# A state's matmul in two fp32r passes instead of one fp32 matmul

### What is the reference?

```python
delta_h = jnp.einsum('bclh,bclhp,bclhn->bchpn', decay_to_end, x_dt, B_exp)

def step(states, inp):
    cd, dh = inp
    return (cd[:, :, None, None] * states + dh, states)
...
y_inter = jnp.einsum('bcihn,bchpn->bcihp', C_exp, all_states)
y_inter = y_inter * (decay_from_start[..., None] * SSD_SCALE)
return (y_intra + y_inter).reshape(Bsz, T, H, P)
...
x = x + s * g
```

### What was edited?

The fp32 matmul of `ct` (C, 64 rows used, 64 rows zero) with `state` becomes two fp32r matmuls. `c_pair` holds the high part of C in rows 0 to 63 and its low part in rows 64 to 127; `s_pair` holds the high part of the state in both halves; `s_low` holds the low part of the state in the upper half and zeros in the lower one. ScalarE makes the high parts, VectorE the low ones. GpSimd clears `s_low` once at the start, and it makes the decayed state (`decay_state`) at another place in its order: behind the gated y of the chunk before, ahead of the next chunk's inputs.

```diff
+        c_pair = sb("c_pair", [P, T], F32R)
+        s_pair, s_low = sb("s_pair", [P, J - 1, DI], F32R), sb("s_low", [P, J - 1, DI], F32R)
...
-        WHEN = {"cum": [4], "taps": [2, 3, 3, 4, 4, 5], "xc": [5, 7], "spread": [32, 32, 33, 33], "decay": [6], "stats": [12],
+        WHEN = {"c_high": [11], "c_low": [10], "cum": [4], "taps": [2, 3, 3, 4, 4, 5], "xc": [5, 7], "spread": [32, 32, 33, 33], "decay": [6], "stats": [12],
...
-        CONSTANTS = 10
+        CONSTANTS = 11
+
+        STATE_LAG = 3
...
             pool.memset(state[:, :, :], 0.0).then_inc(s_const, 1)
-            pool.wait_ge(s_const, 8)
+            pool.memset(s_low[:, :, :].bitcast(F32), 0.0).then_inc(s_const, 1)
+            pool.wait_ge(s_const, 9)
...
+                def decay_state(j):
+
+                    grown_ready.wait(pool, b)
+                    state_ready.wait(pool, b, j - 1)
+                    pool.tensor_tensor(state_d[:, j - 1, :].rearrange("p (h n) -> p h n", h=H),
+                                       state[0:N, j - 1, :].rearrange("p (h n) -> p h n", h=H),
+                                       grown[0:N, 1, j, :].unsqueeze(2).to_broadcast([N, H, HP]), ALU.mult)\
+                        .then_inc(stated_ready.sem, 1)
...
                     yield SLOT["y"][j] + 1
-                    if 0 < j < J - 1:
-
-                        grown_ready.wait(pool, b)
-                        state_ready.wait(pool, b, j - 1)
-                        pool.tensor_tensor(state_d[:, j - 1, :].rearrange("p (h n) -> p h n", h=H),
...
                     if j + 2 < J:
+                        if j + 1 < J - 1:
+                            decay_state(j + 1)
                         yield from chunk_inputs(j + 2)
...
+                yield WHEN["c_high"][0]
+                ct_ready.wait(act, b)
+                filled["y"].wait_previous(act, b)
+                act.activation(c_pair[0:N, :], ct[0:N, :], ACT.Copy).then_inc(c_high_ready.sem, 1)
+
+                def state_high(j):
+
+                    state_ready.wait(act, b, j)
+                    filled["y"].wait_previous(act, b, j + 1)
+                    act.activation(s_pair[0:N, j, :], state[0:N, j, :], ACT.Copy)
+                    act.activation(s_pair[N:2 * N, j, :], state[0:N, j, :], ACT.Copy).then_inc(s_pair_ready.sem, 1)
...
+                    if j + 1 < J:
+                        yield SLOT["y"][j] + STATE_LAG
+                        state_high(j)
...
+                def state_low(j):
+
+                    s_pair_ready.wait(dve, b, j)
+                    filled["y"].wait_previous(dve, b, j + 1)
+                    dve.tensor_tensor(s_low[0:N, j, :], state[0:N, j, :], s_pair[0:N, j, :].bitcast(F32), ALU.subtract)\
+                        .then_inc(s_low_ready.sem, 1)
...
+                yield WHEN["c_low"][0]
+                c_high_ready.wait(dve, b)
+                filled["y"].wait_previous(dve, b)
+                dve.tensor_tensor(c_pair[N:2 * N, :], ct[0:N, :], c_pair[0:N, :].bitcast(F32), ALU.subtract)\
+                    .then_inc(c_pair_ready.sem, 1)
...
+                    if j + 1 < J:
+                        yield SLOT["y"][j] + 2
+                        state_low(j)
...
                     if j:
-                        state_ready.wait(pe, b, j - 1)
-                        last = pe.matmul(ps[:, DI:2 * DI], ct[:, t], state[:, j - 1, :], start=True, stop=True)
+                        c_pair_ready.wait(pe, b)
+                        s_low_ready.wait(pe, b, j - 1)
+                        pe.matmul(ps[:, DI:2 * DI], c_pair[:, t], s_low[:, j - 1, :], start=True, stop=False)
+                        last = pe.matmul(ps[:, DI:2 * DI], c_pair[:, t], s_pair[:, j - 1, :], start=False, stop=True)
```

More of the change, by code:

```diff
@@ L275, in build @@
         stated_ready, state_ready = signal("state_decayed", J), signal("state_ready", J)
+        c_high_ready, c_pair_ready = signal("c_high_part_ready", 1), signal("c_low_part_ready", 1)
+        s_pair_ready, s_low_ready = signal("state_high_parts_ready", J - 1), signal("state_low_part_ready", J - 1)
         s_kept = signal("s_kept", J)
@@ L529, in scan @@
                     yield SLOT["y"][j] + 1
-                    if 0 < j < J - 1:
-                        grown_ready.wait(pool, b)
-                        state_ready.wait(pool, b, j - 1)
-                        pool.tensor_tensor(state_d[:, j - 1, :].rearrange("p (h n) -> p h n", h=H),
-                                           state[0:N, j - 1, :].rearrange("p (h n) -> p h n", h=H),
-                                           grown[0:N, 1, j, :].unsqueeze(2).to_broadcast([N, H, HP]), ALU.mult)\
-                            .then_inc(stated_ready.sem, 1)
                     y_ready.wait(pool, b, j)
@@ L575, in _ @@
                       grown_ready, decay_ready, affexp_ready, cw_kept, ss_ready, ygt_ready,
-                      u_read, shared_high_ready, gate_ready):
+                      u_read, shared_high_ready, gate_ready, c_high_ready, s_pair_ready):
                 s.start(act)
@@ L752, in _ @@
                       top8_ready, replaced_ready, route_step, smask_ready, xdt_ready, yint_ready, y_ready,
-                      state_ready, s_kept, da_step, prod_ready,
+                      state_ready, c_pair_ready, s_low_ready, s_kept, da_step, prod_ready,
                       fin_step, fin_read):
@@ L906, in output @@
                         .then_inc(s_kept.sem, 1)
-                for j in range(2):
-                    yield SLOT["xct"][j] + 1
-                    chunk_inputs(j)
+                def state_low(j):
[3 more added lines that the diff above has]
+                        .then_inc(s_low_ready.sem, 1)
+                yield SLOT["xct"][0] + 1
+                chunk_inputs(0)
+                yield WHEN["c_low"][0]
[3 more added lines that the diff above has]
+                    .then_inc(c_pair_ready.sem, 1)
+                yield SLOT["xct"][1] + 1
+                chunk_inputs(1)
                 for j in range(J):
```

### Where does the old version spend its time?

How to read it: one execution, slowest core, us unless ns; L and a number is a source line. 1 busy time by engine, 2 the same in 40 slices (tenths; PEclk the granted TensorE clock), 3 DMA queues, 4 the chain that set the end, 5 groups by cost and what they waited for, 6 DMA issues and landing times.

```text
span 578.8 us, 8146 instructions
## 1 busy us (share of the span) xinstructions
PE 565.6 (98%) x2370; PEld 388.2 (67%) x2370; DVE 383.0 (66%) x937; ACT 304.3 (53%) x619; POOL 242.8 (42%) x313
## 2 busy tenths in 40 slices
PE   6979999999999999999999999999999999999996
PEld 6747676667666775667756667667766667566763
DVE  4978576774867658656676766677486774865543
ACT  3963374834557354752648337492465734475332
POOL 4337515263172531645424651526417263172540
PEclk9989999999999999999999999999999999999999
DMA  7464325432255421554234532443325532155320
GB/s 258 161 203 147 127 74 172 165 134 102 78 187 193 151 76 69 190 188 161 73 112 146 191 128 74 157 157 137 123 74 191 182 120 99 49 195 202 137 82 18
DMA packets 28891, 79.34 MB, mean 137 GB/s; under 512 B 3120, under 2 KB 9648, under 8 KB 28592
## 3 DMA queue, kind: packets, MB, share of 16 engines
q1 hardware_dynamic: 28128, 78.53, 39.4%
q10 hardware_dynamic: 720, 0.30, 0.2%
HBM read 75.67 MB, written 3.15 MB: 136 GB/s over the span
## 4 chain that ended last, share of the span: by engine, by line
PE 94%; DMA 2%; ACT 2%; DVE 1%; issue 1%; POOL 0%; SPq 0%; PEldq 0%; DVEq 0%; ACTq 0%; POOLq 0%
PE bank L1195 38%; PE bank L1030 12%; PE bank L1032 12%; PE bank L1031 12%; PE bank L1138 5%; PE bank L1122 2%; PE bank L1142 2%; PE bank L1147 2%; PE bank L1092 1%; PE bank L1106 1%; PE bank L1114 1%; PE bank L1101 1%; PE bank L1093 1%; DMA cwb<-cw_rows 1%; DMA cw_rows<-cws 1%
## 5 line engine op out<-in xcount | busy, mean ns | idle before, releaser
L1195 PE MATMUL bank<-prod,dn 128*128 128x512 f32 x512 | 248.4, 595 | 0.0
L968 DVE TENSOR_TENSOR prod<-bank,cwb 128x512 f32<-128x512 f32 x256 | 171.7, 682 | 89.6 <-ACT bank L689 81.9
L689 ACT ACTIVATE bank<-bank 128x512 f32<-128x512 f32 x264 | 146.7, 580 | 50.1 <-PE bank L1032 48.7
L1030 PE MATMUL bank<-xl,up_hi 128*128 128x512 f32 x264 | 147.7, 560 | 3.7 <-DVE prod L968 3.4
L1195 PEld LDWEIGHTS bank<-prod,dn 128*128 128x128 f32 x512 | 96.0, 190 | 56.7 <-issue 41.8
L1032 PE MATMUL bank<-xh,up_hi 128*128 128x512 f32 x264 | 104.2, 395 | 0.0
L1031 PE MATMUL bank<-xh,up_lo 128*128 128x512 f32 x264 | 103.7, 393 | 0.0
L517 POOL TENSOR_TENSOR mix<-decay,smask 128x512 f32<-128x512 f32 x32 | 41.9, 1310 | 132.2 <-DVE smask L898 132.1
L506 POOL TENSOR_TENSOR spread_hi<-upper,da_hi 128x512 fp32r<-128x512 f32 x32 | 34.7, 1085 | 94.5 <-DVE da_lo L817 94.5
L1030 PEld LDWEIGHTS bank<-xl,up_hi 128*128 128x128 f32 x264 | 50.0, 189 | 30.7 <-issue 19.0
L1031 PEld LDWEIGHTS bank<-xh,up_lo 128*128 128x128 f32 x264 | 50.1, 190 | 23.5 <-issue 20.4
(11 more groups left out here) (140 smaller groups left out, 748.5 us busy)
## 6 DMA issues: line engine op xcount, KB each, us to landing
cwb<-cw_rows SPq DMA_DIRECT2D x127, 512.0 KB, 4.2
x_tok<-x SPq DMA_DIRECT2D x8, 256.0 KB, 2.8
dn<-w_down SPq DMA_DIRECT2D x2, 1024.0 KB, 12.0
x_res<-x_t SPq DMA_DIRECT2D x8, 256.0 KB, 2.6
out<-S SPq DMA_DIRECT2D x8, 256.0 KB, 4.4
landing<-w_up SPq DMA_DIRECT2D x3, 512.0 KB, 9.2
cw_rows<-cws SPq DMA_DIRECT2D x16, 64.0 KB, 2.1
prod<-w_up SPq DMA_DIRECT2D x1, 512.0 KB, 7.3
```

The source lines that it names most:

```text
L689: act.activation(hid[:, :], hid[:, :], ACT.Silu).then_inc(u_read.sem, 1)
L968: dve.tensor_tensor(prod[:, p % DEPTH, :], u_bank(b, p)[:, :], cwb[:, i % BLOCKS, k % 2, :], ALU.mult)\
L1030: pe.matmul(out_, lhs_hi, rhs_lo, start=start, stop=False)
L1195: pe.matmul(bank[Y_BANK][:, :], dn[:, k, :], prod[:, p % DEPTH, :], start=False, stop=(p == NP))\
```

### How fast was the old version?

| what | value |
|---|---|
| time, median of 3 runs | 580.79 us (580.61 to 582.02) |
| time of the profiled execution | 580.77 us |
| its span | 578.8 us |
| granted TensorE clock, mean | 0.997 |
| TensorE busy | 565.6 us (98%) |
| VectorE busy | 383.0 us (66%) |
| ScalarE busy | 304.3 us (53%) |
| GpSimd busy | 242.8 us (42%) |
| share of TensorE in the chain that ended last | 94% |
| L1142, the state's term | 48 records, 15.6 us |
| L1195, `down` | 512 records, 248.4 us |

### What happened to the run time?

The kernel now needs 0.89% more time.

The changed kernel takes 586.4 us (median of 4 runs, 584.39 to 587.65) against 580.78 us before; the ratio is 1.0089, with a 95% interval of 1.0057 to 1.0121. It is slower by 5.6 us. The profiled execution is the slowest of the four, 587.65 us with a span of 585.9 us, 7.1 us longer than the span before.

The account below looks back on a forecast made before the run. TensorE was taken to set the time, busy 98% of the span and 94% of the chain of waits. The sum was 580.8 - 3.6 + 0.6 + 0.3, about 578.1 us, range 576.4 to 580.4.

Parts of the forecast that it names:

- The matmul pair: TensorE at y: two fp32r passes replace one fp32 matmul, 0.34 us for 0.49, at 24 places, saving 3.6 us.
- The rival that was named: TensorE at y: a 256-column pass takes 0.23 us, the pair 0.55, total 582.8 us; slower was given 0.07.
- perhaps a few tenths where VectorE is late with a product: TensorE waiting on VectorE: no wait expected at y, only late products, put down as 0.3 us.
- The added 33 us of work on two engines with room: New copies on ScalarE, about 18 us, and subtractions on VectorE, about 15 us; engines busy 53% and 66%.
- The start: GpSimd clears one more tile ahead of TensorE's constants; first part moves out 0.5 to 0.7 us, 0.6 in the sum.
- The decayed state's new place: GpSimd makes the decayed state earlier, taking 7 us of waiting in all from VectorE, off the path.

### Why was the prediction wrong?

The forecast was 578.1 us, faster; measured were 586.4 us, slower. The main cause: the state's new copies stood too late in ScalarE's order, so VectorE waited for them with the experts' products behind it, and TensorE waited for the products.

- **The matmul pair: right.** It was to take 0.34 us in place of 0.49. It takes 0.32 to 0.33. With the old matmul put back into the changed kernel the time rises from 586.4 to 590.1 us. That this is 3.7 us, where 3.6 were forecast for the pair, is partly chance, as either kernel's four runs lie up to 3.3 us apart; in the timelines the pair gives 0.38 us in each sequence but the last, and 0.59 in the last, about 3.3 us in all if the first is counted like the others. In a sequence where TensorE waits for a late product a faster TensorE waits longer. The rival that was named, a pass of 256 columns as dear as one of 512, did not occur.
- **The step that failed: "perhaps a few tenths where VectorE is late with a product".** The forecast asked whether the state's parts would be ready for TensorE's matmul, found some 4 us of slack (4.5 us at the least of the three places, 6.4 and 6.9 at the others), and put 0.3 us down for the rest. TensorE indeed never waits at the state's term. But VectorE takes its work in order, and the change put the subtraction one slot ahead (two slots after the chunk's y) of the ScalarE copies that it needs (three slots after it), and those stand behind ScalarE's other work: for the third of a sequence's three states behind three pairs of evictions of the next sequence and a SiLU. VectorE waited 64.0 us there in all, up to 5.5 at a time, with the experts' products behind it. At one place a product whose SiLU had started 3.4 us earlier stood behind the subtraction (0.76 us in the kernel before), which cost TensorE 0.50 us; at another, copies and subtraction came between a SiLU and its product, and the next products reached TensorE late, which cost 0.64 and 0.10 us. The slack that counted was that of the next product in VectorE's queue, and it was not looked up.
- **The main cause of the slowdown, shown:** the place of ScalarE's copies. With these put right behind the square of y, and not one operation less, the wait fell from 64.0 to 6.5 us and the time from 586.4 to 578.1 us, 8.3 us where 0.3 had been put down. With GpSimd's clear of `s_low` moved out of the start as well, the same reordering brought 586.8 us to 579.1 us on one chip. With the copies one slot earlier the wait of 5.5 us fell to 0.7 while the one of 2.0 us stayed, and the time was 582.1 us. With the new matmuls taken out and the copies left in place, the wait stayed (65.4 us) and the kernel took 590.1 us.
- **The added 33 us of work on two engines with room: right that it costs little by itself.** ScalarE's busy time rose by 21.2 us and VectorE's by 13.2, against 18 and 15 forecast. The faster order does all of it. What cost was the order: a sequence takes 69.65 us in the changed kernel and 68.7 us with the copies in the better place.
- **The start: size and reason not borne out.** The forecast put 0.6 us down for the clear of one more tile ahead of the constants. The transposes did move by 0.56 us, but x was used 0.56 us later too, and with the clear moved out of the way the kernel took 586.8 us, no less than 586.4. The profiled execution lost 2.1 us by its first projection, 1.1 of them in a batch of warm-up matmuls that ran at half pace, and some more in the first projections behind it. That batch was slow in both profiles with the clear moved away, and quick in three of four with it in place, so it is no effect of the clear that these runs can show. In those three quick ones the first copy of a projection came at 12.53 to 12.62 us, 0.4 to 0.5 later than the 12.16 before. x itself came late in all six kernels with the new tiles, whether the clear was moved away or not (first used at 5.43 to 5.63 us, against 4.85 and 5.07 without the tiles); why, and whether the clear would cost anything if x came in time, stays open.
- **The decayed state's new place: right that it is off the path.** Alone in the kernel before it gave a ratio of 1.0007 (0.9993 to 1.0020), though its wait of 7.1 us on VectorE was gone.
- **The sum of the profiled span:** the end of the first sequence comes 3.2 us later (99.69 against 96.53 us; 2.1 of it up to the first projection), the six sequences behind it take 0.67 us more each, 4.0 in all, and the last one takes off 0.06, together 7.1 us.

That the mended order gives 578.1 us, the number forecast for the change, is partly chance: its gain is 0.3 us a sequence and not 0.48, and the kernel before took 581.7 us beside it and not 580.8.

### What carries over to other kernels?

When work is added to an engine that has room, look up who stands behind it in that engine's queue, and not only whether its own result is early enough. A step on an in-order engine that needs another engine's result should not stand ahead of that result's slot; the producer's place counts with all that stands before it, above all evictions that wait for matmuls. The runs here moved the producer (ScalarE's copies) forward; moving the consumer (VectorE's subtraction) back was not run. In a kernel that repeats itself, the distance from one period's mark to the next, and the offsets of one instruction within it, show a loss of half a microsecond in a place that a total of waits can't.

### What did the runs show of the hardware?

An fp32 matmul of 256 columns took 0.49 us from start to start, an fp32r pass 0.12 to the next matmul, and 0.20 as the first one behind fp32 work. The Trainium skill, "FP8 and Floating Point Precision", section "TensorE Precision Notes", says that true fp32 takes four passes through the array; 0.49 us for four and 0.12 for one agree.

TensorE's pace in the first 15 us differed between runs. In the kernel after, the ten warm-up records that followed a gap of 0.40 us took 2.50 us, and the first projections of 388 columns behind them stood some 0.33 us apart; before, the batch took 1.38 us and the projections stood 0.18 us apart. The windows view gives a granted clock of 1.00 for both stretches, so the half pace is read from the distances of the rows, and that it was the clock is not shown. In the eight profiles the slow batches began at 10.69, 10.77 and 10.82 us and the quick ones at 10.00, 10.21, 10.57, 10.64 and 10.67 us. The clear stood ahead of the constants in one of the three slow ones and in three of the five quick ones. What decides it was not tried. The kernel before itself ranged from 580.76 to 582.89 us in 19 runs on one chip. The nine with a mean granted clock of 0.992 to 0.994 took 581.83 us or more, the ten at 0.995 to 0.997 took 581.70 or less; on another chip two of 13 runs, at 0.997, took 582.05 and 583.05 us and do not fit. How much of these 2 us lies in the start was not looked at.

With the copies right behind the square of y, TensorE's four transposes of the next x at the first state's place took 0.62 us from the first start to the start of the next matmul, and 0.36 us in the changed kernel and in the kernel before. That is where 0.25 us of the first pair's gain went. It is 0.62 us too with the copies one slot earlier, and 0.43 us in the kernel before with the decayed state alone moved, and in these three VectorE's four normalising steps of that x took 3.07 or 3.08 us, against 2.42 and 2.76 in the other two; why was not tested.
